# Multiplications by zeros in TensorE's waits of a graph and mixture-of-experts kernel

## The diff under test

A function `keep_warm(n, outp)` issues n matmuls that multiply zeros by zeros into a bank. It is called at eight places of TensorE's program: 12 times as soon as VectorE has cleared `zero_bf`, ahead of the first block; 8 times ahead of `base(0)`; 7 times after block 14; 5 times in each of the last four blocks' `aggregate`, ahead of the wait for the gathered rows (256 columns wide; the others are 512); 9 times ahead of the last `seats`; 14 times ahead of the first expert's transposes, 4 times between the transposes of its tiles, and 6 times behind them.

```diff
@@ -787,9 +787,15 @@
             pe.sem_inc(S["tpe_ready"], 2 * KD)
             pe.sem_inc(S["sort_used"], 2)
             pe.sem_inc(S["lg_ready"], UN)
+            def keep_warm(n, outp, start=True):
+
+                for i in range(n):
+                    pe.matmul(outp, lhsT=zero_bf[:, 0:P], rhs=zero_bf[:, 0:outp.shape[1]], start=start, stop=start)
+
+            pe.wait_ge(S["eps_ready"], 1)
+            keep_warm(12, b(1))
             pe.wait_ge(S["const"], 1)
             pe.wait_ge(S["w_in"], 16 * KD)
-
 
             def turn_row(t):
                 pe.wait_ge(S["xn_ready"], t + 1)
@@ -854,7 +860,7 @@
                                          rhs=at_blk[:, c, :], start=False, stop=False)
                 last.then_inc(S["sort_used"], 1)
 
-            def aggregate(Q, n, u, tiles, fetched_tiles, own=None, first=False):
+            def aggregate(Q, n, u, tiles, fetched_tiles, own=None, first=False, warm=0):
                 pe.wait_ge(Q["acc_added"], n * UN + used(AG, u))
                 if own is not None:
 
@@ -864,6 +870,7 @@
                                   rhs=wlr[:, k, D:2 * D], start=(k == 0), stop=False)
                     pe.matmul(b(AG[u])[:, 0:D], lhsT=ones_row[:, :], rhs=bias_sum[:, :],
                               start=False, stop=False)
+                keep_warm(warm, b(AG[u])[:, 0:D], own is None)
                 pe.wait_ge(Q["fetch"][u], fetched_tiles * 16)
                 if first:
                     pe.wait_ge(S["first_hot_ready"], n * UN + (u + 1))
@@ -881,7 +888,8 @@
                     tiles = TAIL[s] if last and u == UN - 1 else POP[s]
                     ahead = (NG * sum(POP[:s]) if u < UN - 1 else (NG - 1) * sum(POP[:s]) + sum(TAIL[:s]))
                     aggregate(S, g + s * NG, u, tiles, g * POP[s] + (ahead + tiles),
-                              own=g + ((s - 1) * NG + 1) if u == s - 1 else None, first=(s == 0))
+                              own=g + ((s - 1) * NG + 1) if u == s - 1 else None, first=(s == 0),
+                              warm=5 if s == SC - 1 and g == NG - 1 and u > 0 else 0)
 
             for t in range(NB + 1):
                 if t < NB:
@@ -889,7 +897,10 @@
                 if t > 0:
                     project(t - 1)
                 if t == UN + 1:
+                    keep_warm(8, b(1))
                     base(0)
+                if t == 3 * UN - 1:
+                    keep_warm(7, b(1))
                 if t == START_HALVES[0]:
                     open_sort()
                 if t in START_HALVES:
@@ -1005,6 +1016,7 @@
                     seats(g - 1)
             seats(NG - 2)
             position(NG - 1, 0)
+            keep_warm(9, b(6))
             seats(NG - 1)
             no_seats(False, True).then_inc(S["seats_ready"], 1)
 
@@ -1014,9 +1026,11 @@
                 pe.matmul(outp, lhsT=left(0), rhs=right(1), start=False, stop=False)
                 return pe.matmul(outp, lhsT=left(1), rhs=right(0), start=False, stop=last)
 
-            def turn_rows(e, s):
+            def turn_rows(e, s, warm=False):
                 pe.wait_ge(S["xn_split"], 2 * e + 2)
                 for t in range(NT):
+                    if warm and t > 0:
+                        keep_warm(4, b(6))
                     pe.wait_ge(s_xs[s][t], 8 * (e - s) + 16)
                     for k in range(KD):
                         last = pe.transpose(b(k)[:, t * P:(t + 1) * P], xs[:, s, t, k * P:(k + 1) * P],
@@ -1058,7 +1072,9 @@
                 for h in range(2):
                     down(e, s, h)
 
-            turn_rows(0, 0)
+            keep_warm(14, b(6))
+            turn_rows(0, 0, warm=True)
+            keep_warm(6, b(6))
             expert(0, 0)
             with pe.Fori(0, (N_EXP - 2) // 2) as q:
                 for s in range(2):
```

## What the kernel has to compute

```python
def gnn(h, edge_row, edge_col, edge_val, weight_l, bias_l, weight_r, bias_r):
    p = h @ weight_l
    agg = jax.ops.segment_sum(edge_val[:, None] * p[edge_col], edge_row, num_segments=3125)
    return agg + bias_l + h @ weight_r + bias_r

def ffn(x, gate_w, gate_b, w1, b1, w2, b2):     # E = 8, C = 489
    probs = jax.nn.softmax(x @ gate_w + gate_b, axis=-1)
    idx = jnp.argmax(probs, axis=-1)
    prb = jnp.take_along_axis(probs, idx[:, None], axis=1)[:, 0]
    one_hot = jax.nn.one_hot(idx, E)
    pos = (jnp.cumsum(one_hot, axis=0) * one_hot).sum(-1).astype(jnp.int32) - 1
    kept = pos < C
    buf = jnp.zeros((E, C, D)).at[idx, jnp.where(kept, pos, C)].set(x, mode='drop')
    hmid = jax.nn.relu(jnp.einsum('ecd,edf->ecf', buf, w1) + b1[:, None, :])
    ybuf = jnp.einsum('ecf,efd->ecd', hmid, w2) + b2[:, None, :]
    return nan_to_num(ybuf[idx, jnp.minimum(pos, C - 1)] * (prb * kept)[:, None])

x = x + gnn(layernorm(x), src, dst, edge_weight, ...)
x = x + ffn(layernorm(x), ...)
```

## Where the time went without the edit

| what | value |
|---|---|
| time, median of 3 | 866.35 us (866.28 to 868.58) |
| profiled execution, its own time | 865.63 us |
| its span in the trace | 863.9 us |
| TensorE matmul busy | 689.7 us, 80% |
| VectorE busy | 653.7 us, 76% |
| GpSimd busy | 520.8 us, 60% |
| mean granted TensorE clock | 0.902 |
| chain that ended last | TensorE 50%, VectorE 35%, issue 7%, DMA 2% |

### Profiler output for the unedited kernel

The page is one execution under the profiler, slowest core; times in us unless marked ns, Lnnn a source line. Parts: engine busy times, 40 slices in busy tenths (PEclk is TensorE's granted clock), DMA queues, the critical chain, the costliest instruction groups (busy, mean ns, idle before and its releaser), DMA issues.

```text
span 863.9 us, 14279 instructions
## 1 busy us (share of the span) xinstructions
PE 689.7 (80%) x4538; PEld 560.4 (65%) x4538; DVE 653.7 (76%) x1796; ACT 284.2 (33%) x706; POOL 520.8 (60%) x541
## 2 busy tenths in 40 slices
PE   4895885898769876887678856787783999999995
PEld 3683664576547654766456635676672999999995
DVE  5885999798999998988798855566554676666762
ACT  5569742000100010000000001232241677776661
POOL 6007755777777777777777777777714044444433
PEclk9796798699989998999899987878875999999998
DMA  7122322333333333333333345555523344445510
GB/s 226 63 70 89 104 84 80 104 105 104 106 106 105 105 104 104 106 105 106 102 108 105 104 130 177 166 166 163 166 91 109 125 108 117 113 130 136 142 22 9
DMA packets 52144, 96.41 MB, mean 112 GB/s; under 512 B 10404, under 2 KB 34932, under 8 KB 52084
## 3 DMA queue, kind: packets, MB, share of 16 engines
q0 software_dynamic: 27136, 64.67, 27.3%
q1 hardware_dynamic: 24660, 30.71, 10.8%
q10 hardware_dynamic: 288, 0.26, 0.1%
HBM read 83.06 MB, written 13.76 MB: 112 GB/s over the span
## 4 chain that ended last, share of the span: by engine, by line
PE 50%; DVE 35%; issue 7%; DVEq 3%; DMA 2%; ACT 1%; POOL 1%; ACTq 0%; POOLq 0%
PE bank L873 14%; DVE late L1170 9%; PE bank L1013 7%; PE bank L1014 7%; PE bank L1015 7%; DVE late L305 6%; DVE early L1194 6%; PE ps_sort L853 5%; DVE nodes L1204 3%; PE bank L863 2%; DVE steps L1099 2%; DVE rank L1140 2%; PE bank L865 1%; PE bank L808 1%; DMA landed<-h_rows,idx 1%
## 5 line engine op out<-in xcount | busy, mean ns | idle before, releaser
L466 POOL DMA_INDIRECT landed<-h_rows,idx x440 | 421.7, 959 | 191.3 <-issue 120.4
L873 PE MATMUL bank<-landed,early 128*128 128x256 f32 x880 | 253.2, 435 | 76.3 <-issue 46.9
L873 PEld LDWEIGHTS bank<-landed,early 128*128 128x128 f32 x880 | 178.3, 214 | 126.1 <-issue 70.5
L598 ACT ACTIVATE idx<-t_dst 128x3 uint32 (+4 forms) x150 | 30.2, 203 | 422.6 <-PE bank L873 422.5
L853 PE MATMUL ps_sort<-late 125*128 125x150 bf16 x1650 | 132.0, 231 | 30.7 <-DVE late L1170 29.7
L853 PEld LDWEIGHTS ps_sort<-late 125*128 125x128 bf16 x1650 | 107.8, 98 | 62.6 <-DVE late L1170 55.2
L1170 DVE TENSOR_SCALAR late<-iota_rank,rank 125x512 bf16<-125x512 f16 (+1 forms) x425 | 129.3, 363 | 0.0
L1204 DVE TENSOR_TENSOR nodes<-nodes,bank 128x256 f32<-128x256 f32 x150 | 61.8, 412 | 85.5 <-PE bank L873 84.7
L1194 DVE TENSOR_SCALAR early<-iota_node,t_src,t_w 128x128 f32<-128x128 f32 x400 | 115.7, 358 | 0.0
L490 POOL DMA_INDIRECT landed<-norm_rows,row_from x32 | 33.9, 1059 | 111.0 <-ACT row_from L723 60.9
L1536 DVE TENSOR_TENSOR hid<-early,hid 128x490 fp32r<-128x490 f32 x64 | 42.6, 666 | 48.4 <-ACT early L744 48.3
(11 more groups left out here) (203 smaller groups left out, 1090.6 us busy)
## 6 DMA issues: line engine op xcount, KB each, us to landing
late<-in_L_ffn_w_dram SPq DMA_DIRECT2D x16, 1024.0 KB, 5.3
landed<-h_rows,idx POOLq DMA_INDIRECT x440
h_rows<-early SPq DMA_DIRECT2D x5, 640.0 KB, 3.4
norm_rows<-early SPq DMA_DIRECT2D x5, 640.0 KB, 3.8
nodes<-in_x_dram SPq DMA_DIRECT2D x4, 640.0 KB, 7.3
out_dram<-nodes SPq DMA_DIRECT2D x4, 640.0 KB
nodes<-in_x_dram SPq DMA_DIRECT2D x1, 512.0 KB
out_dram<-nodes SPq DMA_DIRECT2D x1, 512.0 KB
```

What stands on the lines that cost most here:

```text
L466: pool.indirect_dma_start(fetched[:, u * NJ + j, :], None, h_rows, bass.IndirectOffsetOnAxis(ap=idx[:, u, j:j + 1], axis=0)).then_inc(Q["f ...
L873: last = pe.matmul(b(AG[u])[:, 0:D], lhsT=hot[:, u * NJ + j, :], rhs=fetched[:, u * NJ + j, :], start=(j == 0 and own is None), stop=(j == ...
```

## A guess before measuring

The prediction placed all gains ahead of a path that TensorE ends, with no work removed. Its terms, -2.5 - 0.5 + 0.8 - 2.6 = -4.8 us, gave 861.6 us, range 857.5 to 866.0.

## Timing with the edit

The edit hardly moved the run time (-0.37%).

The kernel with the change takes 861.55 us, the median of 20 runs (859.08 to 864.64), beside 865.36 us (860.76 to 868.58) of the kernel before in the same rounds: ratio 0.9963, 95% interval 0.9953 to 0.9974, so 2.2 to 4.1 us less, 3.2 by the ratio. The profiled execution took 859.5 us by its own time, with a span of 857.8 us.

What follows compares the result with a forecast made beforehand.

Steps and rivals of the forecast that it cites:

- -2.5 us at the start: First blocks: full clock brings VectorE's shift and the blocks after the 3.24 us wait forward; counted 2.5 us in all.
- -0.5 in the last blocks: Last blocks' sums: some 1 us left from the full clock, less 0.55 us for the zeros in the last block.
- +0.8 at the seats: Ahead of the last seats: nine zeros need 4 us in a wait of 2.98, costing up to 1 us.
- -2.6 at the first expert: First expert: fourteen products at 0.41 us would take 0.22, giving 2.7 us; six zeros about fit into the wait.
- some 3 had been taken for the full clock: Start: full clock in the first three blocks would bring VectorE's shift some 3 us forward.
- an allowance: Start: twelve zeros done by about 7 us, two ahead of the first block, so the clock may fall again.
- The forecast had put this at about 1 us: Blocks after the wait of 3.24 us: full clock would bring them about 1 us more.
- The way in which the forecast could have failed: Clock falls behind each run of zeros; seats' and last blocks' zeros stay on the path: 868 us; chance of slower 0.10.

## Looking back

### Why the prediction was right in its number, and where its terms were off

The forecast was 861.6 us, faster, by four terms: -2.5 us at the start, -0.5 in the last blocks, +0.8 at the seats, -2.6 at the first expert, -4.8 in all. The kernel took 861.55 us; by the ratio 0.9963 (0.9953 to 0.9974) it gained 3.2 us, between 2.2 and 4.1. The direction and the largest term were right. That the time fits to a tenth is luck: the forecast counted its 4.8 us from 866.35 us, but in the rounds of the result the kernel before took 865.36 us, and the gain that was forecast too large made up for it. Most of the gain comes from one of the four places.

**The main cause is the clock of the first expert's products.** Before, TensorE had mostly waited for gathered rows; the granted clock was 0.50, the low one of its two levels, and fourteen products started 0.41 us apart before the clock rose at about 670.8 us. From there on they start 0.22 us apart, and TensorE is busy without a pause nearly to the end, so each 0.19 us counts: 14 x 0.19 = 2.7 us. With zeros in the whole of that wait, the longest pause left in it was 1.57 us, the granted clock was 1.00, and the products started 0.22 us apart from the second one on. From the first product to the end of the span it took 196.2 us in the three traces with these zeros and 198.0 to 198.8 in the five without. A kernel with these zeros alone gained 1.6 to 4.0 us (861.37 beside 864.42 us of the kernel before); one with everything else in the change gave 1.7 us less to 0.8 us more (863.77 beside 864.42 us). The term of -2.6 measured -1.8 to -2.6, since the clock rose at a different product from one execution to the next (behind ten to fourteen of them).

The Trainium skill, on the page "TensorE: Matmul & The Clock Gate", section "What's actually happening", names two levels of the clock, 1.2 and 2.4 GHz, and none between them. The trace agrees: 0.50 and 1.00 granted, 0.41 and 0.22 us for the same product. The same section of the Trainium skill says that how many products run at the low clock varies from execution to execution of one kernel. The traces agree: of the first expert's products fourteen ran at the low clock in the trace of the kernel before, and ten in that of the change without these zeros.

**The start was mis-sized: forecast -2.5 us, measured about -0.8.** The forecast let the first blocks' gain reach VectorE's shift (a step of the next group's normalisation) and from there, as VectorE stays busy, the gathers and the end in full. Two steps came short. The twelve zeros end at 7.24 us and the first block comes at 9.24, and in the trace of the change the clock fell again behind the first four products (1.21 us, then 1.91); the shift came 1.18 us earlier, where some 3 had been taken for the full clock. For that the forecast had made an allowance, but not for the second step: VectorE's counting of edges behind the shift grows longer when it comes earlier. With twenty zeros instead of twelve all of the first blocks ran at the full clock and the shift came 1.97 us earlier, but VectorE's total, with which the counting ends, only 0.84 us. In seven of the eight traces one to three of the counting's ten operations ran long (1.15 to 1.54 us, where the others of their kind take 0.39 to 0.41 or 0.68), and each of these lay beside GpSimd's work on the edges' weights, which ended at 18.4 to 19.2 us. From the shift to the total it took 6.93 us before, 8.06 with the twenty zeros, and 5.57 when sixty zeros had put the counting behind GpSimd's work. This is read from the traces; no run moved GpSimd's work itself.

What passes VectorE does reach the gathers and the end: a start that opened the gathers 3.7 us later made the kernel 4.2 to 8.9 us slower. The first gather started at 65.3 to 65.9 us in the three traces with twelve zeros and at 65.9 to 66.6 in the three with none; the means are 0.8 us apart. Of that only 0.3 us are there where TensorE takes up VectorE's total (22.57 us in the mean, beside 22.87). The rest comes behind it: the first gather followed the total by 42.9 to 43.0 us where the first block behind the total ran at the full clock, in all four traces with the eight zeros ahead of `base(0)` and in one without, and by 43.7 us where it ran at the low one, in the kernel before and one other. (With sixty zeros it was 43.7 us too; there later blocks ran at the low clock.) The forecast had put this at about 1 us. No kernel had these eight zeros alone, so their share is not shown.

**What the last blocks gave can't be told; the forecast was -0.5.** With their zeros alone the kernel took 864.10 us beside 864.56, 1.7 us less to 1.5 us more (ratio 0.9980 to 1.0017), which holds both -0.5 and nothing. The step in doubt is that five zeros keep the clock up for the sum behind them. They are short (0.72 us at the full clock, 1.25 at the low one), and ahead of the first of these sums TensorE waits on for gathered rows behind them. Of the twelve sums of eight products in the four traces with zeros five ran wholly or in part at the low clock (3.06 to 3.78 us, where the full clock needs 1.89), and of the same twelve in the four traces without, seven (2.80 to 3.78 us). From the last gather to the end of the last sum it took 7.7 to 11.1 us with zeros and 7.6 to 10.7 without. That spread of 3.5 us, by which of these sums meet the low clock, may well be why executions of one kernel lie more than 5 us apart (859.08 to 864.64 for the change); that is argued from eight traces, not tested.

**The seats were right: forecast +0.8, measured +0.7.** The nine zeros ahead of the last `seats` took 4.00 us at the low clock in a wait of 2.98, and the seats then followed the zeros instead of VectorE: 12.4 us from the last sum to VectorE's reading, in both traces with these zeros, 11.7 to 11.8 in the six without. In the change without these nine the first expert's products were at the full clock all the same, so they buy nothing there. In the timing alone this does not show (ratio 0.9967 without the nine, 0.9963 for the whole change).

**The sum.** -0.8 at the start, +0.7 at the seats and -2.2, the middle of the first expert's term, make -2.3 us, with the last blocks left out as not resolved; the runs say -2.2 to -4.1, with 3.2 in the middle. What gives the 0.9 us between the two stays open. The two traces of the kernel before and of the change differ by 6.1 us, but 1.5 us of that lie in the gathers and 1.4 in the last sums, which spread over 3.6 and 3.5 us among the eight traces, in ranges that overlap with zeros and without. The way in which the forecast could have failed, the clock low again behind each run of zeros while the seats' zeros stay on the path, did happen in part: behind the twelve zeros of the start and behind five of the twelve runs of zeros ahead of the long last sums.

### What to carry to other kernels

Zeros paid in this kernel where three things held: the engine that they speed up sets the end from there on, they fill the wait nearly up to the first real product, and they end before its data come. Count their length at the low clock (0.44 us for 512 columns here): the nine ahead of the last `seats` ran at it and overran a wait of 2.98 us. Where another engine stands behind the faster one, as VectorE does at the start, read what it passes on before you add the gain to the end. And price each place by a kernel of its own, with the same stretch read from several traces: one pair of traces gave the last blocks 1.4 us, and with their zeros alone the runs showed 1.7 us less to 1.5 us more.

### What the runs showed of the hardware that was not expected

- The granted clock at the head of a trace isn't to be trusted: in the kernel before the windows show 1.00 from 9 to 15 us, while four products took 2.07 us there and 1.03 us later on. The durations tell the clock.
- The clock can be up or down behind the same wait: behind VectorE's total, after a wait of 3.24 us, the kernel before ran at the low clock (granted 0.51 from 22 to 28 us), while in the kernel with the first expert's zeros alone, in which nothing is changed there, after a wait of 3.30 us the products took 1.03 us, the full clock.
